# Attention's value product: f32 probabilities as the moving operand in 32-column tiles of TensorE

**Trace summary.** The page is one execution under the profiler, slowest core; times in us unless marked ns, Lnnn a source line. Parts: engine busy times, 40 slices in busy tenths (PEclk is TensorE's granted clock), DMA queues, the critical chain, the costliest instruction groups (busy, mean ns, idle before and its releaser), DMA issues.

```text
span 198.9 us, 6220 instructions
## 1 busy us (share of the span) xinstructions
PE 161.4 (81%) x2294; PEld 123.4 (62%) x2294; DVE 107.6 (54%) x324; ACT 84.0 (42%) x173; POOL 116.7 (59%) x113
## 2 busy tenths in 40 slices
PE   7765956799999899987899993619878899989950
PEld 2243724577777677765668863314448898989940
DVE  1686567755899898979434580307011534444520
ACT  0442576544565565678675441000022433534410
POOL 5055023797799999976746067364310756667770
PEclk9997999755899999999658998555996999999995
DMA  5866353799300000000000013137484767849310
GB/s 147 292 239 199 119 198 134 233 342 385 110 3 3 3 5 3 5 3 3 3 0 3 0 58 109 54 107 263 157 271 168 253 203 207 297 142 314 106 41 15
DMA packets 18031, 25.87 MB, mean 130 GB/s; under 512 B 2366, under 2 KB 11456, under 8 KB 18000
## 3 DMA queue, kind: packets, MB, share of 16 engines
q1 hardware_dynamic: 16016, 21.70, 33.0%
q0 software_dynamic: 1408, 3.22, 4.6%
q10 hardware_dynamic: 576, 0.54, 0.8%
HBM read 10.23 MB, written 4.69 MB: 75 GB/s over the span
## 4 chain that ended last, share of the span: by engine, by line
PE 45%; POOL 20%; issue 10%; DVE 9%; another core or an unknown queue 6%; ACT 3%; DMA 3%; SPq 1%; POOLq 0%; ACTq 0%; DVEq 0%
POOL prob_lo L389 14%; PE bankA L875 7%; PE bankC L1188 6%; POOL out L426 4%; PE bankX L1199 3%; PE bankU L1199 3%; PE bankU L1007 3%; PE bankA L935 3%; PE bankC L914 2%; DMA x_sb<-in_x 2%; DVE mcol L672 2%; PE bankC L904 2%; POOL qk_st L420 2%; PE bankC L940 1%
## 5 line engine op out<-in xcount | busy, mean ns | idle before, releaser
L389 POOL TENSOR_TENSOR prob_lo<-prob 128x1024 f16<-128x1024 f32 x31 | 58.2, 1897 | 15.6 <-ACT prob L515 13.5
L672 DVE TENSOR_REDUCE mcol<-bankA 128x4 f16<-128x512 f32 x64 | 41.1, 683 | 7.9 <-PE bankA L935 7.9
L515 ACT ACTIVATE prob<-bankC 128x1024 f32<-128x1024 f32 x32 | 32.5, 1021 | 11.0 <-PE bankC L945 11.0
L410 POOL DMA_INDIRECT sorted_rows<-token_row,slot x16 | 15.8, 984 | 17.4 <-DVE slot L759 13.4
L846 DVE TENSOR_SCALAR qk_st<-bankC,qk_st 128x128 f32<-128x128 f32 x40 | 12.2, 347 | 24.6 <-PE bankC L1188 24.6
L1023 PEld LDWEIGHTS bankU<-v_sb,prob 128*128 128x128 bf16 x256 | 20.9, 99 | 6.2 <-DVE attn L696 3.4
L1023 PE MATMUL bankU<-v_sb,prob 128*128 128x9 f16 x256 | 23.0, 169 | 1.9 <-POOL prob_lo L389 1.3
L585 ACT ACTIVATE qk_st<-bankA 128x128 f32<-128x128 f32 x20 | 5.4, 277 | 43.2 <-PE bankA L1176 38.3
L426 POOL DMA_INDIRECT out<-qk_st x20 | 19.8, 990 | 6.4 <-issue 6.4
L1024 PE MATMUL bankU<-v_sb,prob 128*128 128x8 f16 x256 | 22.6, 168 | 0.0
L1025 PE MATMUL bankU<-v_sb,prob_lo 128*128 128x9 f16 x256 | 22.6, 167 | 0.0
(11 more groups left out here) (118 smaller groups left out, 308.6 us busy)
## 6 DMA issues: line engine op xcount, KB each, us to landing
qk_st<-experts SPq DMA_DIRECT2D x20, 322.0 KB
qk_st<-sorted_rows SPq DMA_DIRECT2D x20, 132.0 KB, 3.2
experts<-in_wexp SPq DMA_DIRECT2D x8, 258.0 KB, 5.5
qk_st<-k_part SPq DMA_DIRECT2D x16, 128.0 KB, 2.1
qk_st<-q_part SPq DMA_DIRECT2D x16, 128.0 KB, 2.1
experts<-in_wexp SPq DMA_DIRECT2D x8, 256.0 KB, 5.6
x_sb<-in_x SPq DMA_DIRECT2D x4, 256.0 KB, 6.0
ctx_sb<-in_ctxT SPq DMA_DIRECT2D x4, 256.0 KB, 6.5
```

The costliest lines, as they stand in the source:

```text
L389: pool.tensor_tensor(prob_lo[:, b % 2, s], prob[:, b % 2, s], hi_of(prob[:, b % 2, s]), ALU.subtract).then_inc(lo_pool, 1)
L515: act.activation(prob[:, b % 2, s], bankC[:, s], ACT.Exp, scale=SCALE).then_inc(exp_done, 1)
L672: dve.tensor_reduce(mcol[:, b % 2, SLOT * i:SLOT * i + NG], bankA[i % 2][:].rearrange("p (g s) -> p g s", g=NG), axis=AX.X, op=ALU.max, ne ...
```

**Old kernel.**

- median of 3 runs: 201.98 us (198.97 to 201.98)
- the profiled execution: its time, its span: 200.82 us, 198.9 us
- TensorE busy / VectorE / ScalarE / GpSimd: 161.4 / 107.6 / 84.0 / 116.7 us
- GpSimd, low parts (L389): 58.2 us in 31 instructions
- VectorE, row maxima (L672): 41.1 us in 64
- chain that ended last: TensorE 45%, GpSimd 20%, issue 10%, VectorE 9%

**Computes.**

```python
# x, ctx: 16 batches of 128 tokens, width 128; 16 heads of width 8
q, k, v = layernorm(x) @ wq.T + bq, ctx @ wk.T + bk, ctx @ wv.T + bv
probs = softmax(q @ k.T / sqrt(8))                   # per head, 128 x 128
x = x + tanh(g_xattn) * ((probs @ v) @ wo.T + bo)
# then a gated expert layer: 8 experts, one per token (argmax of a gate), 128 -> 512 -> 128
x = x + tanh(g_ffn) * experts(layernorm(x))
```

**Modification.** V is stored once, in f32, each head's 8 columns inside a block of 32 columns that is zero elsewhere. The probabilities are the moving operand, in f32, 128 columns; four heads (g = 0 to 3) go to the four 32-column tiles of TensorE and write 32 partitions each of `bankU`; four such groups (i) accumulate. A second set of products, with a block of ones as weights, writes the sums, already repeated over a head's 8 rows. The output is thus transposed: VectorE inverts 128x128 sums and multiplies, and `wo` follows directly. The row maxima are taken two banks at a time. The low parts of V and of the probabilities, the transpose of the result and ScalarE's copy of it are gone, and fillers are fewer. GpSimd clears the new V blocks at the start.

```diff
-        v_sb = sb("v_sb", [128, NB, NH, VC], F16)
+        v_sb = sb("v_sb", [128, NB, NG, NG, SLOT])
+        one_sb = sb("one_sb", [128, NG, SLOT])
...
-            pool.memset(v_sb[:, :, :, DH:DH + 1], 1.0).then_inc(v_init, 1)
-            pool.memset(v_sb[:, :, :, VC - 1:VC], 0.0).then_inc(v_init, 1)
+            for c in range(NC):
+                pool.memset(v_sb[:, c * CB:(c + 1) * CB], 0.0).then_inc(v_init, 1)
...
-            for b in range(NB):
-                if b < NB - 1:
-                    lo_part(b, 0)
-                lo_part(b, 1)
-                if b in (1, 3, 5):
-                    add_gbias(b // 2 + 1)
+            for c in range(1, NC):
+                add_gbias(c)
...
-            def ev_attnT(b):
-                act.wait_ge(attnT_mm, b + 1)
-                if b >= 2:
-                    act.wait_ge(wo_mm, b - 1)
-                act.activation(attnT[:, b % 2, :], bankX[:, 0:T], ACT.Copy).then_inc(attnT_ev, 1)
...
-            def rowmax(b, i):
-                dve.wait_ge(s1_mm, 4 * b + i + 1)
+            def rowmax(b, n):
+                dve.wait_ge(s1_mm, 2 * b + n + 1)
...
-                dve.tensor_reduce(mcol[:, b % 2, SLOT * i:SLOT * i + NG], bankA[i % 2][:].rearrange("p (g s) -> p g s", g=NG),
+                dve.tensor_reduce(mcol[:, b % 2, 2 * SLOT * n:2 * SLOT * (n + 1)].rearrange("p (i w) -> p i w", i=2)[:, :, 0:NG],
+                                  bankA2[:].rearrange("p (i g s) -> p i g s", i=2, g=NG),
                                   axis=AX.X, op=ALU.max, negate=True).then_inc(max_done, 1)
...
-                dve.reciprocal(rden[:], sums(b)[:, :, DH]).then_inc(rden_done, 1)
+                dve.reciprocal(rden[:], bankU[:, T:2 * T]).then_inc(rden_done, 1)
...
-                dve.tensor_tensor(attn[:, b % 2, :].rearrange("p (h d) -> p h d", h=NH), sums(b)[:, :, 0:DH],
-                                  rden[:].unsqueeze(2).to_broadcast([128, NH, DH]), ALU.mult).then_inc(attn_done, 1)
+                dve.tensor_tensor(attnT[:, b % 2, :], bankU[:, 0:T], rden[:], ALU.mult).then_inc(attn_done, 1)
...
             for i in range(NB):
+                if i >= 3:
+                    invert(i - 3)
+                    normalise(i - 3)
                 rowmax(i, 0)
-                rowmax(i, 1)
                 if i == 0:
                     q_lo_part(1)
-                    v_lo_part(1)
                     k_lo_part(2)
                 if i == 1:
                     k_lo_part(3)
                 if i >= 3:
-                    invert(i - 3)
-                if i >= 4:
-                    residual(i - 4)
+                    residual(i - 3)
+                rowmax(i, 1)
+                if i < 2:
+                    q_lo_part(i + 2)
                 if i >= 3:
-                    normalise(i - 3)
-                rowmax(i, 2)
-                rowmax(i, 3)
...
             def times_v(b, n):
...
                 for i in (2 * n, 2 * n + 1):
-                    for g in range(NG):
-                        h = 4 * g + i
-                        u = bankU[:, h * UC:(h + 1) * UC]
-                        s = slice((4 * i + g) * T, (4 * i + g + 1) * T)
-                        v_hi_1, v_lo = v_sb[:, b, h, 0:UC], v_sb[:, b, h, UC:UC + DH]
-                        pe.matmul(u, hi_of(prob[:, b % 2, s]), v_hi_1, start=True, stop=False)
-                        pe.matmul(u[:, 0:DH], hi_of(prob[:, b % 2, s]), v_lo, start=False, stop=False, skip_group_check=True)
-                        ins = pe.matmul(u, prob_lo[:, b % 2, s], v_hi_1, start=False, stop=True)
+                    for at, weights in ((0, None), (T, one_sb[:, i, :])):
+                        for g in range(NG):
+                            s = slice((4 * i + g) * T, (4 * i + g + 1) * T)
+                            ins = pe.matmul(bankU[SLOT * g:SLOT * g + SLOT, at:at + T],
+                                            v_sb[:, b, g, i, :] if weights is None else weights, prob[:, b % 2, s],
+                                            start=(i == 0 and at == 0), stop=(i == NG - 1), skip_group_check=True)
                 ins.then_inc(pv_mm, 1)
...
             for i in range(2, NB):
                 scores_and_shifted(i, 0, i - 2)
                 max_T(i - 1)
+                times_v(i - 2, 0)
+                fill_U(2)
                 if i >= 3:
-                    fill_U(2)
-                    times_v(i - 3, 1)
-                if i >= 4:
-                    times_wo(i - 4)
+                    times_wo(i - 3)
                 scores_and_shifted(i, 1, i - 1)
-                times_v(i - 2, 0)
-                fill_U(3)
-                if i >= 3:
-                    attn_T(i - 3)
+                times_v(i - 2, 1)
```

More of the change, by code:

```diff
@@ L42 @@
 SCALE = float(DH) ** -0.5
-VC = 2 * (DH + 1)
-UC = DH + 1
 ROW = 2 * D + 8
@@ L126, in program @@
         xnT = prob[:, 0, 2 * CT:4 * CT].rearrange("p (n t) -> p n t", n=2)
-        prob_lo = sb("prob_lo", [128, 2, NH * T], F16)
-        rden = sb("rden", [128, NH])
-        attn = sb("attn", [128, 2, D])
+        rden = sb("rden", [128, T])
         attnT = sb("attnT", [128, 2, T])
@@ L181, in program @@
         outb = over_q(OBUF, D)
-        bankA = [ps(f"bankA{n}", [128, 512]) for n in range(2)]
+        bankA2 = ps("bankA", [128, 2 * 512])
+        bankA = [bankA2[:, 512 * n:512 * n + 512] for n in range(2)]
         bankC = ps("bankC", [128, 4 * 512])
@@ L193, in program @@
         attn_zero = sem("attn_zero")
-        mcol_zero, v_init, fill_done, ids_done = (sem(n) for n in ("mcol_zero", "v_init", "fill_done", "ids_done"))
+        mcol_zero, v_init, one_init, fill_done, ids_done = (sem(n) for n in ("mcol_zero", "v_init", "one_init", "fill_done", "ids_done"))
         eps_set, bn1, agg1, std1, rst1, nmr1, xn_dve, xn_pool = (
@@ L197, in program @@
         xnT_mm, xnT_ev, q_mm, k_mm, v_mm = (sem(n) for n in ("xnT_mm", "xnT_ev", "q_mm", "k_mm", "v_mm"))
-        q_hi, q_lo, k_hi, k_lo, v_hi, v_lo = (
-            sem(n) for n in ("q_hi", "q_lo", "k_hi", "k_lo", "v_hi", "v_lo"))
+        q_hi, q_lo, k_hi, k_lo, v_ev = (
+            sem(n) for n in ("q_hi", "q_lo", "k_hi", "k_lo", "v_ev"))
         q_ready = [sem(f"q_ready{c}") for c in range(NC)]
@@ L205, in program @@
         s1_mm, max_done, mT_mm, mT_ev = (sem(n) for n in ("s1_mm", "max_done", "mT_mm", "mT_ev"))
[L206 to L209, removed]
+        s2_mm, exp_done, pv_mm = (sem(n) for n in ("s2_mm", "exp_done", "pv_mm"))
+        rden_done, attn_done, wo_mm, x2_done = (
+            sem(n) for n in ("rden_done", "attn_done", "wo_mm", "x2_done"))
         bn2, agg2, std2_done, rst2, nmr2_done, xn2_act, xn2_dve = (
@@ L244, in of_dve, with v_place @@
             return 0 if b < LAST else (b - LAST + 1) // 2
-        def hi_of(p):
-            return p.bitcast(BF16).rearrange("p (n two) -> p n two", two=2)[:, :, 1]
+        def v_place(c):
+            flat = v_sb[:, c * CB:(c + 1) * CB].rearrange("p b g i w -> p (b g) (i w)")
+            return bass.AP(flat.tensor, flat.offset, [flat.ap[0], [NG * SLOT, CB * NG], [SLOT + DH, NG], [1, DH]])
         block = ctx.enter_context(nc.Block())
@@ L356, in _ @@
         def _(pool):
-            pool.memset(v_sb[:, :, :, DH:DH + 1], 1.0).then_inc(v_init, 1)
-            pool.memset(v_sb[:, :, :, VC - 1:VC], 0.0).then_inc(v_init, 1)
+            for c in range(NC):
+                pool.memset(v_sb[:, c * CB:(c + 1) * CB], 0.0).then_inc(v_init, 1)
+                if c == 0:
+                    pool.memset(one_sb[:], 0.0).then_inc(one_init, 1)
+                    pool.wait_ge(one_init, 1)
+                    for i in range(NG):
+                        pool.memset(one_sb[:, i, DH * i:DH * i + DH], 1.0).then_inc(one_init, 1)
             pool.memset(fill[:], 1.0).then_inc(fill_done, 1)
@@ L470, in v_hi_part @@
                 act.wait_ge(v_mm, c + 1)
-                act.activation(v_sb[:, c * CB:(c + 1) * CB, :, 0:DH],
-                               vbank.rearrange("p (b h d) -> p b h d", b=CB, h=NH), ACT.Copy).then_inc(v_hi, 1)
+                act.wait_ge(v_init, c + 1)
+                act.activation(v_place(c), vbank.rearrange("p (n i d) -> p n i d", i=NG, d=DH), ACT.Copy).then_inc(v_ev, 1)
             def q_hi_part(c):
@@ L487, in _ @@
             std_x(2)
-            act.wait_ge(v_init, 2)
             v_hi_part(0)
@@ L512, in exps @@
                     act.wait_ge(pv_mm, 2 * (b - 2) + half + 1)
-                    act.wait_ge(lo_pool, lo_count(b - 2, half))
                 s = slice(half * 1024, half * 1024 + 1024)
@@ L559, in _ @@
                     q_hi_part(3)
-                if i >= 3:
-                    ev_attnT(i - 3)
                 if i == NORM2_ROUND:
@@ L569, in _ @@
             ev_x2T(0)
-            ev_attnT(NB - 2)
             ev_x2T(1)
             norm2(1, range(2 * CB, 3 * CB))
-            ev_attnT(NB - 1)
             ev_x2T(2)
@@ L613, in scale1 @@
```

(133 more changed lines are left out.)

10 lines of the change are left out of this document (removed).

**Forecast.** With GpSimd's work gone, the prediction took VectorE to set the attention round, at about 4.6 us per batch. From 202 us, +8 us for the rounds and -1 us for start and tail gave 209 us, range 198 to 229 us.

**Effect.** The changed kernel takes 209.78 us (median of 10 runs, 207.03 to 216.66) against 202.43 us of the kernel before (median of 10, 198.97 to 210.59).

What follows compares the result with a forecast made beforehand.

Steps and rivals of the forecast that it cites:

- VectorE's reciprocal, 8 times as wide: Attention rounds, VectorE: growing from 16 to 128 elements, the reciprocal takes an estimated 0.9 us, 0.65 us more per batch.
- Four heads at once in the column tiles: Attention rounds, TensorE: 32 f32 products, four at once, make 1.8 us per batch, which fits under 4.6 us.
- the case in which they don't: Attention rounds, TensorE: f32 halves prevent full overlap, products take 3.6 us per batch, the round 5.6 us, the kernel 225 us.
- GpSimd's low part: Attention rounds: taking out GpSimd's subtraction frees at most a few tenths of a microsecond per batch, VectorE and TensorE being close behind.
- with the waits it keeps now: Attention rounds: VectorE needs 4.25 us of work per batch, about 4.6 us with its present waits, 0.6 us more.
- The sum over the rounds: Attention rounds: 0.6 us more per batch over 13 rounds, +8 us.
- start and tail: Start loses V's low parts, tail the transpose and ScalarE's copy, against longer reciprocals: -1 us together.

**Why the prediction was right, and where its steps were not.**

The prediction was 209 us and the measurement 209.8 us. Its direction and main cause hold: VectorE's reciprocal, eight times as wide, lengthens the attention round. That the sum comes within 1 us is partly luck, as one term was too large and others were too small or had the wrong sign.

- **Main cause: VectorE's reciprocal, 8 times as wide.** The prediction estimated 0.9 us for 128 elements; the trace shows 0.943 us against 0.256. With only this put into the kernel before, it took 211.2 us against 202.9 (206.8 against 201.1 between the shortest executions), and its round 4.46 us against 4.01. With the changed kernel's reciprocal cut to 16 columns, it took 204.4 us, against 202.9 of the kernel before, and its round was 4.17 us instead of 4.88. Taken out or put in, the wide reciprocal moves the time by most of what the change costs. The Trainium skill (VectorE: DVE Perf Modes, section "First, the fixed hardware budget") describes the reciprocal as an iterative divide with a repeat count of 8; here it costs (943 - 256)/112 = 6.1 ns an element, against (1220 - 683)/512 = 1.05 ns for a row maximum, a factor of 6. The trace agrees that the reciprocal is much the slower per element; no run here shows the repeat count itself.
- **Four heads at once in the column tiles.** The prediction counted on 1.8 us per batch for 32 f32 products if they overlap, and kept 225 us as the case in which they don't. They overlap: groups of four follow each other by 0.22 to 0.24 us, about the 0.22 us that one such product takes alone. The Trainium skill (TensorEngine Tiling (Array Packing), section "Key Properties") says that tiles operate in parallel; the trace agrees.
- **GpSimd's low part.** The prediction said that taking it out frees at most a few tenths of a microsecond per batch. Without any low part the kernel before kept its round of 4.01 us exactly. It gained 5.2 us all the same (197.7 against 202.9 us); in the profiled executions 3.8 us lie between the reciprocals of batch 11 and 15, at the end of attention. The estimate for the rounds was right, and the gain outside them was not in the sum.
- **The step that failed first: "with the waits it keeps now".** The prediction put VectorE's work at 4.25 us per round, where the trace shows 4.2, added its old waits, and got a round of 4.6 us. It is 4.88 us, because VectorE also waits 0.59 us for the residual's product, which stands behind 1.08 us of value products and the fillers, and these wait for VectorE's scaling in turn: the products have one bank. Issuing the `wo` product first did not help, the round went to 5.07 us and the time to 218.5 us, of which the round explains about 2.5 us. Leaving out the fillers took the round only to 4.75 us, with no change in the time (209.4 us).
- **The sum over the rounds was too large.** It said +8 us. From the reciprocal of batch 0 to that of batch 13 the profiled spans differ by 5.0 us. A steady round grew by 0.87 us, more than the 0.6 us of the prediction, but the kernel before is not at its steady 4.01 us in all of these rounds: three of them ran at a clock of 0.50 to 0.59 and took 5.3 to 7.0 us, where the changed kernel ran at 1.00.
- **The step that failed by sign: start and tail, "-1 us".** The start is 0.5 us shorter, and what follows the reciprocal of batch 15 is 1.3 us longer. The end of attention, from the reciprocal of batch 13 to that of batch 15, is 6.7 us longer (18.0 against 11.3 us) in the profiled executions. There the value products of the last batch wait for the scaling of batch 14, which waited for ScalarE; TensorE stood still for 3.9 us and then worked at a clock of 0.54. With that order turned round the stretch took 12.0 us at full clock, but the median fell by under 1 us only (209.0 against 209.8 us), so the share of this stretch in the typical run is not settled.

The parts compare, with no claim that they add up exactly, as follows: without low parts 5.2 us less, with the wide reciprocal alone 8.3 us more, the whole change 7.4 us more between medians; 4.7 us less, 5.7 and 8.1 us more between the shortest executions. That leaves 4 to 7 us. The new loop over the single bank, the end of attention, and the standstill told of below are the candidates; they were not told apart.

**What to carry to other kernels.**

- A layout that removes a transpose can repeat a small operand over many columns. Here the sums went from 16 columns to 128, and the one slow operation on them paid for it.
- An engine that fills the chain of waits may be held by nothing but its own pace beside equals. Look at how busy the others are before its removal is counted as a gain: here three engines stood at 92 to 98%, and the removal of GpSimd's work left the round at 4.01 us.
- When the output of a loop has one buffer, its writer waits for its reader. All that stands behind the writer in that engine's order then lies on the loop. Here one reordering moved the wait instead of removing it. A wait elsewhere can come onto the path by this: VectorE's 3.9 us of waiting for ScalarE at the end of attention stopped TensorE for 3.9 us.

**What the runs showed of the hardware that was not expected.**

TensorE stood still in the middle of a group of value products, in all five traces of kernels with the new products, for 1.1 to 2.3 us in one piece and with no releaser that the profile shows; the traces of kernels with the old products have nothing of the kind in that stretch. TensorE's timeline of the changed kernel with batch 14's inversion moved ahead of the statistics' scale, with the idle time in brackets:

```profile
51.38 0.39 PE L969 MATMUL bankU<-prob,v_sb 128*32 128x128 f32 x6
54.11 0.42 PE L969 MATMUL bankU<-prob,v_sb 128*32 128x128 f32 x1 [2.34 <-issue]
```

And that of the changed kernel without the fillers in the rounds:

```profile
49.88 0.40 PE L969 MATMUL bankU<-prob,one_sb 128*32 128x128 f32 x6
51.97 0.41 PE L969 MATMUL bankU<-prob,one_sb 128*32 128x128 f32 x2 [1.69 <-issue]
```

The place seems to go by the number of instructions. In all five traces 587 matmul instructions start before the stop. With the fillers, 246 instructions of value products and 8 fillers are among them; without the fillers, 254 of value products, so the stop stands eight products' instructions further on in the program. At neither place has the program a wait.

It comes as the large transfers of the start run out (in the changed kernel their share falls from 0.88 between 52 and 54 us to 0.03 after it). In two of the five executions (that with batch 14's inversion moved, and that with the reciprocal cut to 16 columns) a stretch at about half clock follows it, as one does behind the 3.9 us of waiting at the end of attention. What stops TensorE there was not tested and stays open.

In the profiled execution of the kernel before with the wide reciprocal alone, three rounds of the middle took 5.76 us each at a granted clock of 0.70, beside rounds of 4.46 us at 1.00; the kernel before ran at 1.00 from 55.6 to 88.5 us. TensorE was busy 3.92 of 4.46 us in the rounds at full clock, against 31.29 of 32.90 us in the kernel before.
